# The order of one step across four engines: probabilities, products, rotations and projection

## The chip, the cores and the metric

The kernel runs on one core of a Trainium2 chip. The metric is the device time of one execution in microseconds (us), median of several runs. One core has five engines, each with its own queue of instructions: TensorE (matrix products, PE in the profile; its weight loads are PEld), VectorE (DVE), ScalarE (ACT), GpSimd (POOL) and SyncE (SP), which only starts DMAs here. The queues run in order and wait for each other on semaphores.

## What is computed

Two parts behind one another on 8 sequences of 512 tokens, 128 wide. The first is causal attention with 16 heads of 8. The second, which the change touches, has six layers of local attention (window 32, each query sees its own window's keys and the 32 before it) and a feed-forward part, each with a residual:

```
q, k, v = split(x @ Wqkv)                  # 16 heads of 64
q = l2norm(q) * qs ; k = l2norm(k) * ksc
q = q * cos * scale + rotate_half(q) * sin * scale
k = k * cos / scale + rotate_half(k) * sin / scale
sim  = q @ k2.T * 8 ; masked outside the band
out  = softmax(sim) @ v2 ; x = x + out @ Wo
x    = x + (a * gelu(gate)) @ W2           # a, gate from a layernorm of x
```

## The kernel before

The second part is `build_stage2`. A layer goes through 8 sequences, each in 8 steps (a step is one of four groups of four heads, and one half of the 512 tokens), and six steps more at the end in which the last ones drain. Steps are numbered n over the whole run. In step n each engine handles several of them at different stages, by the lags `LAG_MIX, LAG_NORM, LAG_SCORE, LAG_VALUE, LAG_WO = 1, 2, 3, 4, 5`: the sums of squares are taken for n-1, `write_qk` for n-2, scores and exponentials for n-3, the transposes and the value product for n-4, the output projection for n-5, the projection of q, k and v for n. `live` says whether a stage runs in a step, `place` gives group, half and buffer.

The order of the work is written out by hand, one `step` function for each engine, and every dependence is a semaphore (`S[...]`, counted up over the run). In one step before the change:

- TensorE (`step` under `block.tensor`): the band mask into the score banks as a product of `ident_b` and `band_b` in bf16 (L1188, waits for `norm_done` of n-3 and the exponentials of n-4), 128 small score products (L1198), transposes of the probabilities (L1178, wait for `probs_done`, written by GpSimd's `normalise`), in two steps of a sequence a feed-forward norm product (L1150, L1154), the projection of q and k into `proj_ps` (L1221 to L1223, waits for `prod_done` of n-1), V into `tr_bank` (L1233 to L1235, waits until the transposed keys are copied away), the output projection (L1246 to L1249), the value product (L1269), the norm sums (L1287, wait for `sqadd_done`).
- VectorE: `least(0)`, `least(1)` (L1043, row extremes of the scores), the copy `pt_second` of the transposed keys (L1062), `y_rest` (L1070), in one step the centring `centre` (L1014), `write_qk` (L792, two instructions; writes `qk` from `inv_norm` and `rotated`, signals `norm_done`), in one step `divide` and `scale_shift` (L1019, L1025), reciprocals (L1050, `rden_done`), and last the two products with the cosine and sine tables (L1102, L1107, `prod_done`) of this same step's projection, after its squares.
- ScalarE: copy of the transposed keys (L907), eight exponentials with their sums (L917), squares of the projection (L946), V copy (L950, from which SyncE's two moves L750 and L751 go on), `y_high` (L958), logarithm and exponential for the norms (L967, L973).
- GpSimd: the addition of the two halves of the squares (L837), `rotate(0)` and `rotate(1)` (L814, combine the two products of n-1), in one step `tokens_rest` (L827), `normalise(0)` and `normalise(1)` (L823, multiply the exponentials of n-3 by `rden`).

Of the kernel before, what the change touches and what calls it, by code (L numbers as in the profile page):

```python
# [18 lines left out]
F32 = mybir.dt.float32  # L19
# [574 lines left out]
def build_stage2(nc, d, res_sb, u_sb, out, depth):  # L594

    with ExitStack() as st:
# [29 lines left out]
        ident_b = sb("s2_ident_b", [P, P], BF16)  # L626
        band_b = sb("s2_band_b", [P, 2, NW * KEYS], BF16)
# [12 lines left out]

        sq = sb("s2_sq", [P, 2, 2, 2, TOKS])
# [155 lines left out]
        def _(pool):  # L797
# [10 lines left out]
            def step(l, s, p, first):  # L808
# [23 lines left out]
                if live(s, p, LAG_MIX, first):  # L832
# [3 lines left out]
                    own = sq[:, place(p, LAG_MIX)[2], :, :, :]  # L836
                    nc.gpsimd.tensor_tensor(own[:, :, 0, :], own[:, :, 0, :], own[:, :, 1, :], ALU.add)\  # L837
# [38 lines left out]
        def _(act):  # L876
# [16 lines left out]
            def step(l, s, p, first):  # L893
# [41 lines left out]
                if live(s, p, LAG_SCORE, first):  # L935
                    exponentials(1)
# [4 lines left out]
                if full:  # L941

                    act.wait_ge(S["proj_done"], n + 1)
                    if not (first and p < 2):
                        act.wait_ge(S["ss_done"], n - 1)
                    nc.scalar.activation(sq[:, place(p, 0)[2], :, :, :], proj_ps[:, :, :, :], ACT.Square)\  # L946
                      .then_inc(S["sq_done"], 1)

                    act.wait_ge(S["v_mm"], n + 1)
                    nc.scalar.activation(v[:, p // TILES, 2 * (p % TILES), :], tr_bank[:, :], ACT.Copy)\  # L950
                      .then_inc(S["v_done"], 1)
# [3 lines left out]

# [47 lines left out]
        def _(dve):  # L1003
            dve.wait_ge(S["const_in"], 48)
            nc.vector.tensor_copy(ident_b[:, :], ident[:, :]).then_inc(S["cast"], 1)
            nc.vector.tensor_copy(band_b[:, :, :].rearrange("p a k -> p (a k)"),
# [27 lines left out]
            def step(l, s, p, first):  # L1034
# [19 lines left out]
                if score:  # L1054
                    least(0)
                    least(1)
# [8 lines left out]
                if live(s, p, LAG_WO, first):  # L1065
                    m, par = n - LAG_WO, place(p, LAG_WO)[2]
                    dve.wait_ge(S["y_done"], m + 1)
                    if not (first and p == LAG_WO):
                        dve.wait_ge(S["wo_done"], m)
# [375 lines left out]
```

## Time and profile before

| | us |
|---|---|
| median of 3 runs | 4150.33 |
| lowest, highest | 4144.84, 4150.61 |
| the profiled execution, its own time | 4145.04 |
| its span in the trace | 4143.2 |
| TensorE busy | 3880.8 |
| ScalarE, VectorE busy | 3146.7, 3144.8 |
| GpSimd busy | 2543.9 |

The profile is one execution. The timeline gives the start and duration of each instruction, with the idle time before it and what ended it in brackets. A matrix product's end is modelled and products overlap in the pipeline, so the distance between starts says what a group costs. On VectorE too the next instruction can start slightly before the recorded end of the last.

### The profile page before, as it was taken

What the parts mean: (1) busy time and instruction counts of PE and PEld (TensorE: products, weight loads), DVE (VectorE), ACT (ScalarE), POOL (GpSimd) and SP (SyncE); (2) the same over time, 40 slices, a digit from 0 to 9 for tenths busy, and PEclk for the clock granted to TensorE, in tenths of its full rate; (3) what the DMA queues carried; (4) which work ended last, traced back from release to release, by engine and by line L of the source; (5) the groups of instructions that cost most, each with busy time, mean ns of one, the idle gap of its engine ahead of it and who ended that gap; (6) DMA issues with size and microseconds to landing.
All of it is one profiled execution on the core that took longest, in us unless ns stands there. A gap on an engine that the chain in (4) does not pass through costs nothing.

```text
span 4143.2 us, 192715 instructions
## 1 busy us (share of the span) xinstructions
PE 3880.8 (94%) x79584; PEld 3037.8 (73%) x79584; DVE 3144.8 (76%) x5678; ACT 3146.7 (76%) x10376; POOL 2543.9 (61%) x2584
## 2 busy tenths in 40 slices
PE   6888886999999999989999999999899999999998
PEld 3555554888866888848888668888488886688884
DVE  6778874888866888848888668888488886688884
ACT  5777775888865888848888658888388886588883
POOL 4766665766645666637666456666276664566660
PEclk9999998999999999999999999999999999999999
DMA  1000001111111111111111111111111111111110
GB/s 35 2 2 2 2 2 51 44 50 44 47 59 39 44 50 47 42 51 44 50 47 45 58 37 47 48 46 44 51 44 50 45 47 58 36 48 45 50 44 24
DMA packets 100984, 167.64 MB, mean 40 GB/s; under 512 B 26224, under 2 KB 33648, under 8 KB 99824
## 3 DMA queue, kind: packets, MB, share of 16 engines
q1 hardware_dynamic: 100080, 154.89, 12.7%
q8 instruction: 653, 10.70, 1.1%
q14 instruction: 251, 2.06, 0.2%
HBM read 26.13 MB, written 2.10 MB: 7 GB/s over the span
## 4 chain that ended last, share of the span: by engine, by line
PE 72%; issue 7%; POOL 3%; DVE 1%; ACT 0%; DMA 0%; SPq 0%; POOLq 0%; DVEq 0%; ACTq 0%
PE s_bank L1198 13%; PE s_bank L1269 10%; PE s_bank L1287 9%; PE s_bank L1178 6%; PE s_proj L1221 4%; PE s_proj L1222 4%; PE s_proj L1223 4%; PE s_bank L1246 2%; PE s_bank L1248 2%; PE s_bank L1249 2%; PE s_bank L1235 2%; PE s_bank L1234 2%; PE s_bank L1233 2%; PE s_bank L1188 2%; PE s_bank L1160 2%
## 5 line engine op out<-in xcount | busy, mean ns | idle before, releaser
L814 POOL TENSOR_TENSOR s_rotated<-s_rotated,s_by_sin 128x512 f32<-128x512 f32 x768 | 976.7, 1293 | 308.8 <-DVE s_by_sin L1107 308.7
L917 ACT ACTIVATE s_probs<-s_bank,s_neg_max 128x64 f32<-128x64 f32 x3072 | 900.3, 309 | 5.7 <-DVE s_neg_max L1043 5.7
L823 POOL TENSOR_TENSOR s_probs<-s_probs,s_rden 128x256 f32<-128x256 f32 x768 | 454.8, 613 | 651.1 <-DVE s_rden L1050 651.1
L1102 DVE TENSOR_TENSOR s_rotated<-s_proj,s_cos 128x1024 f32<-128x1024 f32 x384 | 469.1, 1222 | 268.1 <-ACT s_sq L946 262.6
L917 ACT ACTIVATION_READ_ACCUMULATOR s_probs<-s_bank,s_neg_max 128x1 f32 x3072 | 632.6, 206 | 0.0
L1198 PE MATMUL s_bank<-s_qk 32*32 32x64 f32 x49152 | 597.1, 224 | 10.3 <-issue 9.6
L1198 PEld LDWEIGHTS s_bank<-s_qk 32*32 32x32 f32 x49152 | 530.0, 103 | 96.8 <-issue 96.0
L792 DVE SCALAR_TENSOR_TENSOR s_qk<-s_inv_norm,s_rotated 128x512 f32<-128x512 f32 x768 | 573.5, 787 | 4.7 <-ACT s_inv_norm L973 4.5
L1221 PE MATMUL s_proj<-s_xs_high,s_w_high 128*128 128x256 f32 x1536 | 495.4, 323 | 66.6 <-POOL s_xs_rest L827 30.6
L213 POOL TENSOR_TENSOR s_probs<-s_probs,s_rden 128x384 f32<-128x384 f32 (+3 forms) x512 | 406.4, 802 | 207.6 <-DVE s_rden L406 203.8
L837 POOL TENSOR_TENSOR s_sq<-s_sq 128x512 f32<-128x512 f32 x384 | 491.8, 1281 | 59.6 <-ACT s_sq L946 59.6
L907 ACT ACTIVATE s_probs_t<-s_bank 64x512 f32<-64x512 f32 x384 | 227.1, 591 | 358.3 <-PE s_bank L1178 358.1
L1107 DVE TENSOR_TENSOR s_by_sin<-s_proj,s_sin 128x1024 f32<-128x1024 f32 x384 | 466.4, 1214 | 0.0
L946 ACT ACTIVATE s_sq<-s_proj 128x1024 f32<-128x1024 f32 x384 | 396.7, 1033 | 73.3 <-PE s_proj L1223 73.3
L1269 PE MATMUL s_bank<-s_probs_t,s_v 128*64 128x64 f32 x12288 | 451.0, 228 | 0.0
L1223 PE MATMUL s_proj<-s_xs_high,s_w_rest 128*128 128x256 f32 x1536 | 436.7, 284 | 0.0
L1222 PE MATMUL s_proj<-s_xs_rest,s_w_high 128*128 128x256 f32 x1536 | 436.1, 284 | 0.0
L1287 PE MATMUL s_bank<-s_sq,s_same_head 128*128 128x256 f32 x1536 | 435.4, 406 | 0.0
L1269 PEld LDWEIGHTS s_bank<-s_probs_t,s_v 128*64 128x64 f32 x12288 | 397.5, 140 | 51.7 <-issue 4.2
L1043 DVE TENSOR_REDUCE s_neg_max<-s_bank 128x4 f32<-128x256 f32 x768 | 291.6, 420 | 189.1 <-PE s_bank L1198 188.4
L1221 PEld LDWEIGHTS s_proj<-s_xs_high,s_w_high 128*128 128x128 f32 x1536 | 293.1, 191 | 99.9 <-issue 36.8
L295 ACT ACTIVATE s_probs<-s_bank,s_neg_max 128x384 f32<-128x384 f32 (+3 forms) x512 | 271.8, 533 | 89.4 <-DVE s_neg_max L397 85.8
(123 smaller groups left out, 8648.0 us busy)
## 6 DMA issues: line engine op xcount, KB each, us to landing
s_v<-s_v SPq DMA_DIRECT2D x384, 192.0 KB
s_v<-s_v SPq DMA_DIRECT2D x384, 64.0 KB
s_qk<-f_wqk SPq DMA_DIRECT2D x6, 1024.0 KB, 5.5
s_xs_raw<-u SPq DMA_DIRECT2D x48, 128.0 KB, 2.5
s_xf<-u SPq DMA_DIRECT2D x48, 128.0 KB, 2.4
s_xs_raw<-u SPq DMA_DIRECT2D x48, 127.8 KB, 2.8
s_xf<-u SPq DMA_DIRECT2D x48, 127.8 KB, 3.2
s_qk<-f_wv SPq DMA_DIRECT2D x6, 512.0 KB, 6.2
```

The lines of the kernel that those rows point to most:

```text
L792: last = nc.vector.scalar_tensor_tensor(qk[:, quad % 2, i, :, at:at + TOKS], by, NORM_CUT, rotated[:, par, i, :, :], ALU.min, ALU.mult)
L814: nc.gpsimd.tensor_tensor(rotated[:, par, :, half, :], rotated[:, par, :, half, :], by_sin[:, :, 1 - half, :], (ALU.subtract, ALU.add)[half])\
L837: nc.gpsimd.tensor_tensor(own[:, :, 0, :], own[:, :, 0, :], own[:, :, 1, :], ALU.add)\
L917: last = nc.scalar.activation(probs[:, par, h, b, :], score_bank[h][:, b * KEYS:(b + 1) * KEYS], ACT.Exp, scale=-1.0, bias=neg_max[:, par, ...
L1102: nc.vector.tensor_tensor(rotated[:, par, :, :, :], proj_ps[:, :, :, :], rot_cos[:, :, :, toks], ALU.mult).then_inc(S["prod_done"], 1)
L1107: nc.vector.tensor_tensor(by_sin[:, :, :, :], proj_ps[:, :, :, :], rot_sin[:, :, :, toks], ALU.mult).then_inc(S["prod_done"], 1)
L1198: last = nc.tensor.matmul(score_bank[e][to:to + WIN, w * KEYS:(w + 1) * KEYS], qk[rows, quad % 2, 0, c, WIN + at:WIN + at + WIN], qk[rows, ...
L1221: nc.tensor.matmul(proj_ps[:, i, c, :], w[0], xs_high[:, s % 2, at:at + TOKS], start=True, stop=False)
L1222: nc.tensor.matmul(proj_ps[:, i, c, :], w[0], xs_rest[:, s % 2, at:at + TOKS], start=False, stop=False)
L1223: last = nc.tensor.matmul(proj_ps[:, i, c, :], w[1], xs_high[:, s % 2, at:at + TOKS], start=False, stop=True)
L1269: last = nc.tensor.matmul(mixed[HD * h:HD * (h + 1), pair, t, :, e, :], v[:, cols, (half * NT + t) * 2 + e, at:at + HD], probs_t[:, e, t, ...
L1287: last = nc.tensor.matmul(ss_bank[:, i * TOKS:(i + 1) * TOKS], same_head[:, :], sq[:, place(p, LAG_MIX)[2], i, 0, :], start=True, stop=True)
```

## The change

All four engines' step functions are reordered; the stages and lags stay.

- TensorE: scores, transposes, feed-forward norm product, output projection, V, value product, norm sums, projection, and at the end of the step the mask for the next step's scores. The mask product is in fp32r instead of bf16 (`ident_r`, `band_r`).
- VectorE: `least(0)`, `pt_second`, `least(1)`, centring, the cosine and sine products of step n-1 (before: of step n, at the end), `write_qk`, reciprocals, `y_rest` (now of n-4, before of n-5), residual, `divide` and `scale_shift`.
- ScalarE: key copy, exponentials of bank 0, V copy, the feed-forward norm's instructions, exponentials of bank 1, `y_high`, logarithm, squares, exponential. The squares have one buffer instead of two.
- GpSimd: the addition, `tokens_rest`, both rotations, both normalisations. `tokens_rest` stood behind the rotations; the rotations wait for the products, which now come from the same step of VectorE.

The core of the diff:

```diff
@@ GpSimd
-                    pool.wait_ge(S["prod_done"], 2 * m + 2)
+                if p == XS_STEP and s < NSEQ - 1:
+                    tokens_rest(s + 1)
+                if live(s, p, LAG_MIX, first):
+                    pool.wait_ge(S["prod_done"], 2 * (n - LAG_MIX) + 2)
                     rotate(0)
                     rotate(1)
-                if p == XS_STEP and s < NSEQ - 1:
-                    tokens_rest(s + 1)
                 if live(s, p, LAG_SCORE, first):
                     normalise(0)
                     normalise(1)
@@ ScalarE
                     exponentials(0)
-                if live(s, p, LAG_SCORE, first):
-                    exponentials(1)
+                if full:
+                    act.wait_ge(S["v_mm"], n + 1)
+                    nc.scalar.activation(v[:, p // TILES, 2 * (p % TILES), :], tr_bank[:, :], ACT.Copy)\
+                      .then_inc(S["v_done"], 1)
...
+                if live(s, p, LAG_SCORE, first):
+                    exponentials(1)
...
+                if full:
+                    act.wait_ge(S["proj_done"], n + 1)
+                    if not (first and p == 0):
+                        act.wait_ge(S["ss_done"], n)
+                    nc.scalar.activation(sq[:, :, :, :], proj_ps[:, :, :, :], ACT.Square)\
+                      .then_inc(S["sq_done"], 1)
@@ VectorE
                     least(0)
-                    least(1)
...
                       .then_inc(S["pt_second"], 1)
...
+                if score:
+                    least(1)
                 if ln and p == LN_STEP + 1:
                     centre(l * NSEQ + s - 1)
+                if live(s, p, LAG_MIX, first):
+
+                    m = n - LAG_MIX
...
+                    dve.wait_ge(S["sq_done"], m + 1)
...
+                    nc.vector.tensor_tensor(rotated[:, par, :, :, :], proj_ps[:, :, :, :], rot_cos[:, :, :, toks],
+                                            ALU.mult).then_inc(S["prod_done"], 1)
...
+                    nc.vector.tensor_tensor(by_sin[:, :, :, :], proj_ps[:, :, :, :], rot_sin[:, :, :, toks],
+                                            ALU.mult).then_inc(S["prod_done"], 1)
                 if norm:
...
                     write_qk(p).then_inc(S["norm_done"], 1)
...
                 if score:
                     inverse_sum(0)
                     inverse_sum(1)
+                if live(s, p, LAG_VALUE, first):
...
+                    nc.vector.tensor_tensor(y_rest[:, :, :], y_bank[:, :].rearrange("p (a t) -> p a t", a=2),
...
+                if not first and s > 1 and p == 0:
+                    divide(l, s - 2)
+                    scale_shift(l, s - 2)
@@ TensorE
-                    pe.wait_ge(S["norm_done"], m + 1)
-                    if not (first and p == LAG_SCORE):
-                        pe.wait_ge(S["exp_done"], 2 * m)
-                    for e in range(2):
-                        nc.tensor.matmul(score_bank[e][:, 0:NW * KEYS], ident_b[:, :], band_b[:, 1 if half or e else 0, :],
-                                         start=True, stop=False, skip_group_check=True)
...
+                if full:
+                    if not (first and p == 0):
+                        pe.wait_ge(S["prod_done"], 2 * n)
+                    quad, half, _ = place(p, 0)
...
+                if live(s, p, LAG_SCORE - 1, first):
+
+                    half = place(p, LAG_SCORE - 1)[1]
+                    pe.wait_ge(S["norm_done"], n + 1 - LAG_SCORE + 1)
+                    if not (first and p == LAG_SCORE - 1):
+                        pe.wait_ge(S["exp_done"], 2 * (n + 1 - LAG_SCORE))
+                    for e in range(2):
+                        nc.tensor.matmul(score_bank[e][:, 0:NW * KEYS], ident_r[:, :], band_r[:, 1 if half or e else 0, :],
+                                         start=True, stop=False, skip_group_check=True)
```

## Rows read from the trace of the kernel before

**Rows 1.** Page, part 1: busy us, share of span, instructions of each engine

```profile
PE 3880.8 (94%) x79584; PEld 3037.8 (73%) x79584; DVE 3144.8 (76%) x5678; ACT 3146.7 (76%) x10376; POOL 2543.9 (61%) x2584
```

**Rows 2.** Timeline, TensorE: start us, us, engine, line, operation, count, idle before

```profile
1934.65 1.15 PE L1269 MATMUL s_bank<-s_probs_t,s_v 128*64 128x64 f32 x32
...
1936.70 0.38 PE L1188 MATMUL s_bank<-s_band_b,s_ident_b 128*128 128x256 bf16 x2
1937.01 1.48 PE L1198 MATMUL s_bank<-s_qk 32*32 32x64 f32 x128
1938.48 0.65 PE L1178 MATMUL s_bank<-s_ident,s_probs 128*128 128x128 f32 x4
1938.89 0.36 PE L1221 MATMUL s_proj<-s_xs_high,s_w_high 128*128 128x256 f32 x1
...
1940.40 0.39 PE L1233 MATMUL s_bank<-s_w_high,s_xs_high 128*128 128x512 f32 x1
...
1941.88 1.15 PE L1269 MATMUL s_bank<-s_probs_t,s_v 128*64 128x64 f32 x32
...
1954.64 0.30 PE L1198 MATMUL s_bank<-s_qk 32*32 32x64 f32 x3 [0.80 <-issue]
```

**Rows 3.** Timeline, GpSimd: normalisations of the same step in two neighbouring sequences

```profile
1920.18 1.19 POOL L823 TENSOR_TENSOR s_probs<-s_probs,s_rden 128x256 f32<-128x256 f32 x2 [1.35 <-DVE s_rden L1050]
...
1981.31 1.19 POOL L823 TENSOR_TENSOR s_probs<-s_probs,s_rden 128x256 f32<-128x256 f32 x2 [1.32 <-DVE s_rden L1050]
```

**Rows 4.** Timeline, GpSimd, in a plain step

```profile
1942.17 1.18 POOL L823 TENSOR_TENSOR s_probs<-s_probs,s_rden 128x256 f32<-128x256 f32 x2 [1.32 <-DVE s_rden L1050]
...
1945.54 2.50 POOL L814 TENSOR_TENSOR s_rotated<-s_rotated,s_by_sin 128x512 f32<-128x512 f32 x2 [0.95 <-DVE s_by_sin L1107]
```

**Rows 5.** Timeline, VectorE, in the same step

```profile
1939.24 0.69 DVE L1062 COPY s_probs_t<-s_bank 64x512 f32<-64x512 f32 x1
1939.97 0.69 DVE L1070 TENSOR_TENSOR s_y_rest<-s_bank,s_y_high 128x512 fp32r<-128x512 f32 x1
1940.58 1.42 DVE L792 SCALAR_TENSOR_TENSOR s_qk<-s_inv_norm,s_rotated 128x512 f32<-128x512 f32 x2
...
1943.10 1.23 DVE L1102 TENSOR_TENSOR s_rotated<-s_proj,s_cos 128x1024 f32<-128x1024 f32 x1 [0.73 <-ACT s_sq L946]
1944.24 1.22 DVE L1107 TENSOR_TENSOR s_by_sin<-s_proj,s_sin 128x1024 f32<-128x1024 f32 x1
1945.72 0.76 DVE L1043 TENSOR_REDUCE s_neg_max<-s_bank 128x4 f32<-128x256 f32 x2 [0.27 <-PE s_bank L1198]
```

**Rows 6.** Timeline, VectorE and GpSimd at once, start of the first layer

```profile
724.58 2.46 DVE L792 SCALAR_TENSOR_TENSOR s_qk<-s_inv_norm,s_rotated 128x512 f32<-128x512 f32 x2 [1.15 <-ACT s_inv_norm L973]
724.75 1.74 POOL L814 TENSOR_TENSOR s_rotated<-s_rotated,s_by_sin 128x512 f32<-128x512 f32 x1
726.44 1.72 POOL L837 TENSOR_TENSOR s_sq<-s_sq 128x512 f32<-128x512 f32 x1
...
736.63 2.98 POOL L814 TENSOR_TENSOR s_rotated<-s_rotated,s_by_sin 128x512 f32<-128x512 f32 x2
737.05 3.11 DVE L792 SCALAR_TENSOR_TENSOR s_qk<-s_inv_norm,s_rotated 128x512 f32<-128x512 f32 x2
```

**Rows 7.** Timeline, from a normalisation to the copy of the keys, first layer

```profile
734.26 1.19 POOL L823 TENSOR_TENSOR s_probs<-s_probs,s_rden 128x256 f32<-128x256 f32 x2
735.58 0.65 PE L1178 MATMUL s_bank<-s_ident,s_probs 128*128 128x128 f32 x4 [0.51 <-POOL s_probs L823]
736.33 0.69 DVE L1062 COPY s_probs_t<-s_bank 64x512 f32<-64x512 f32 x1
```

**Rows 8.** Waits over the span: engine, line, waited for, us, times, longest

```profile
PE s_bank L1246 <- DVE s_y_rest L1070: 40.4, 24, 1.8
```

**Rows 9.** Windows: us, busy of PE PEld DVE ACT POOL, PEclk, DMA, GB/s

```profile
1765.00:1767.50 2.50, 0.82 (x6) 0.61 (x7) 2.44 (x5) 1.81 (x10) 0.00 (x0) 1.00 0.00 0
1767.50:1770.00 2.50, 2.50 (x36) 2.28 (x37) 1.10 (x4) 1.12 (x8) 1.18 (x2) 0.55 0.03 7
```

More of the change, by code:

```diff
@@ L1064, in step @@
                       .then_inc(S["pt_second"], 1)
[L1065 to L1069, printed above, removed]
-                    nc.vector.tensor_tensor(y_rest[:, :, :], y_bank[:, :].rearrange("p (a t) -> p a t", a=2),
-                                            y_high[:, par, :, :].bitcast(F32), ALU.subtract).then_inc(S["y_rest"], 1)
+                if score:
+                    least(1)
                 if ln and p == LN_STEP + 1:
                     centre(l * NSEQ + s - 1)
+                if live(s, p, LAG_MIX, first):
+                    m = n - LAG_MIX
+                    _, half, par = place(p, LAG_MIX)
+                    toks = slice(half * TOKS, (half + 1) * TOKS)
+                    dve.wait_ge(S["sq_done"], m + 1)
+                    if not (first and p < LAG_MIX + 2):
+                        dve.wait_ge(S["norm_done"], m - 1)
+                    nc.vector.tensor_tensor(rotated[:, par, :, :, :], proj_ps[:, :, :, :], rot_cos[:, :, :, toks],
+                                            ALU.mult).then_inc(S["prod_done"], 1)
+                    if not (first and p == LAG_MIX):
+                        dve.wait_ge(S["add_done"], 2 * m)
+                    nc.vector.tensor_tensor(by_sin[:, :, :, :], proj_ps[:, :, :, :], rot_sin[:, :, :, toks],
+                                            ALU.mult).then_inc(S["prod_done"], 1)
                 if norm:
@@ L1081, in step @@
                     write_qk(p).then_inc(S["norm_done"], 1)
-                if not first and s > 1 and p == 0:
-                    divide(l, s - 2)
-                    scale_shift(l, s - 2)
                 if score:
@@ L1087, in step @@
                     inverse_sum(1)
+                if live(s, p, LAG_VALUE, first):
+                    m, par = n - LAG_VALUE, place(p, LAG_VALUE)[2]
+                    dve.wait_ge(S["y_done"], m + 1)
+                    if not (first and p == LAG_VALUE):
+                        dve.wait_ge(S["wo_done"], m)
+                    nc.vector.tensor_tensor(y_rest[:, :, :], y_bank[:, :].rearrange("p (a t) -> p a t", a=2),
+                                            y_high[:, par, :, :].bitcast(F32), ALU.subtract).then_inc(S["y_rest"], 1)
                 if not first and p == WO_STEP - 1:
@@ L1287, in step @@
                         last = nc.tensor.matmul(ss_bank[:, i * TOKS:(i + 1) * TOKS], same_head[:, :],
-                                                sq[:, place(p, LAG_MIX)[2], i, 0, :], start=True, stop=True)
+                                                sq[:, i, 0, :], start=True, stop=True)
                     last.then_inc(S["ss_done"], 1)
+                if full:
+                    if not (first and p == 0):
+                        pe.wait_ge(S["prod_done"], 2 * n)
+                    quad, half, _ = place(p, 0)
+                    at = WIN + half * TOKS
+                    for i in range(2):
+                        for c in range(2):
+                            w = [part[:, quad, 2 * i + c, :] for part in wqk]
+                            nc.tensor.matmul(proj_ps[:, i, c, :], w[0], xs_high[:, s % 2, at:at + TOKS], start=True, stop=False)
+                            nc.tensor.matmul(proj_ps[:, i, c, :], w[0], xs_rest[:, s % 2, at:at + TOKS], start=False, stop=False)
+                            last = nc.tensor.matmul(proj_ps[:, i, c, :], w[1], xs_high[:, s % 2, at:at + TOKS],
+                                                    start=False, stop=True)
+                    last.then_inc(S["proj_done"], 1)
+                if live(s, p, LAG_SCORE - 1, first):
[6 more added lines that the diff above has]
+                                         start=True, stop=False, skip_group_check=True)
                 if s == NSEQ and p == 0:
```

71 lines of the change are left out of this document (17 added, 54 removed).

## The prediction

> **What bounds the kernel now.** I read the engine shares of the page first [rows 1]: TensorE is busy 94% of the span, the next engines 76%. Then TensorE's timeline over one plain step of the six-layer part [rows 2]: the groups follow each other without an idle piece, value products (with the norm sums behind them) 2.05 us, mask 0.31, scores 1.47, transposes 0.41, projection 1.51, V and output projection together 1.48. The sum is 7.23 us, which is the distance between two value products. A sequence of eight steps takes 61.13 us, read from two normalisations of the same step of neighbouring sequences [rows 3]; eight plain steps would be 57.8, and the rest is the two feed-forward norm products, an instruction pause in the scores (0.80 us in the one shown, [rows 2]) and small waits. So TensorE's own work is the bound, and the other engines have slack in each step: GpSimd needs two rotations, two normalisations and one addition, and stands idle between them [rows 4].
>
> Why the slack is usable today: VectorE makes the two products with the cosine and sine tables last in its step, GpSimd rotates at the start of the next one, and the normalisation waits only for the reciprocals in the middle of VectorE's step. From there to the transposes that need it there is most of a TensorE step.
>
> **What the change does to these waits.** No product, exponential or copy is added or taken away, apart from the mask going from bf16 to fp32r. All the rest is order, so the sum is made from the loops which the new order closes. I write VectorE's step from the start of the cosine product, at 0.
>
> In the new order VectorE's step is: first reduction, copy of the transposed keys (waits for the transposes), second reduction, cosine product, sine product, `write_qk`, reciprocals, `y_rest`. GpSimd rotates only when both products are done, and normalises after both rotations. TensorE transposes those probabilities in the very next step, behind scores whose mask (now at the end of the step before) waits for `write_qk`. Both ways back to the copy of the keys, and so to the next cosine product, lie within one step.
>
> Way A, through GpSimd:
> - Cosine to sine 1.14, sine product 1.22 [rows 5]: products done at 2.36. GpSimd starts 0.08 later, at 2.44 (the sine of 1944.24 ends at 1945.46, the rotations start at 1945.54, [rows 4, 5]).
> - The two rotations. Undisturbed a pair takes 2.50 [rows 4]. Now `write_qk` follows the sine product directly on VectorE, so the two run at the same time. Today the rotations meet it mainly at the start of a layer, and there each is held up by the other [rows 6]: where `write_qk` began 0.17 before the second rotation, that rotation took 1.74 and the addition behind it 1.72, and the two instructions of `write_qk` 2.46, against 1.42 in a plain step [rows 5] (that one still meets the end of a rotation). The start distance from rotation to addition is 1.69. The new order gives the same pattern (`write_qk` begins at about 2.28, GpSimd at 2.44), so I take 2 x 1.69 and the rotations end at 5.82. Bounds for the pair: 2.50 undisturbed, 3.38 as taken.
> - Normalisations 1.19, then 0.13 until TensorE's transposes start (734.26 + 1.19 = 735.45, start 735.58, [rows 7]): 7.14.
> - Transposes to the copy 0.75 (735.58 to 736.33, [rows 7]), copy to the next VectorE instruction 0.73 (1939.24 to 1939.97, [rows 5]), second reduction 0.36 (half of the pair's 0.76, less a little overlap, [rows 5]): 8.98, say 8.97. This is the next cosine product.
>
> The 0.73 was a choice: the next pair of instructions on VectorE starts only 0.61 apart although both last 0.69 [rows 5]. The copy writes the lower 64 partitions only, the others all. The Trainium skill ("VectorE: DVE Perf Modes", section "Two Vector instructions with no wait between them") states that an instruction whose output starts in another group of 32 partitions than the last one's is held until everything earlier on VectorE is done. By that rule the 0.73 holds in the new order also; without it the loop would be 0.1 shorter, about 40 us over the kernel.
>
> Way B, through VectorE and TensorE: `write_qk` from 2.28 for 2.46 [rows 6], to 4.74; about 0.08 to TensorE; mask 0.31 and scores 1.47 [rows 2]: 6.6. TensorE then waits about half a microsecond for the probabilities, so A decides.
>
> TensorE's own way in that step: transposes at 7.14 - 8.97 = -1.83, output projection until about -0.65 (an estimate, 0.78 of the 1.48), then V waits for the copy of the keys (-1.08 + 0.69 + 0.08 = -0.3), V until 0.4, value products and norm sums 2.05 until 2.45, projection (products done 2.44) until 3.96, then it waits until 4.82 for `write_qk`. So TensorE idles about 0.3, 0.9 and 0.5 us per step. The fp32r mask is covered by the last of these: two fp32r products of 256 columns cost 0.25 by the projection's rate (1.51 for twelve, [rows 2]) and at most some 0.6 with their first weight load, against 0.31 for bf16; up to 0.4 more is hidden, without the cover it would be some 100 us. ScalarE's square now follows the projection and has from 3.96 to 8.97; the V copy moves forward between the exponentials, so SP's two value moves start earlier in the step, and nobody is queued behind them. The moved subtraction of token rests on GpSimd stands before the rotations, in a stretch where it waits for the products anyway: nothing.
>
> **The sum.** A plain step goes from 7.23 to 8.97. Steps that differ, per sequence: the centring stands before the cosine product in one step, 0.6 by its neighbour of the same shape [rows 5]; the division at the sequence's first step reads two SBUF tensors while the normalisations want to start, between 0 and 0.69, I take 0.4; of the 0.80 pause half a microsecond is covered by TensorE's wait, 0.36 remains. The two norm products are covered by TensorE's idle time. A sequence becomes 8 x 8.97 + 1.36 = 73.1, against 61.13, or 1.50 per step. The loop is closed from about the fourth step of a layer, so I count 60 of 64 steps in six layers: 360 x 1.50 = 540. At the layers' ends the new order has `y_rest` ready a step earlier: the 40.4 us that TensorE waits for it [rows 8] go, but one or two steps there get the slower rotations; I take 20 off. The profiled execution took 4145 us (its span 4143 and 2 around it), so it would be 4665; the median of before lies 5 above its profiled execution, so I put 4670.
>
> GpSimd and VectorE holding each other is the dearest term: 0.88 of the 1.74. The Trainium skill ("GPSIMD Engine Reference", section "Key points") says that GpSimd shares its SBUF interfaces with VectorE and contends with VectorE instructions that have two SBUF inputs. `write_qk` is such an instruction, the products (one input from PSUM) are not; for `write_qk` the rows agree [rows 6]. By that rule alone, with no row to price it, the step would be 8.1 plus something unknown.
>
> **Rivals.**
> - The rotations are held up once or not at all: `write_qk` may slip between two of them. Once: 8.5 per step, 4145 + 45 x (8 x 8.51 + 1.36 - 61.13) - 20 = 4500. Not at all: 8.1 per step, 4350. For it: each rotation undisturbed is 1.25. Against: every overlap of the two in the trace shows it.
> - GpSimd gets in first. Then `write_qk` takes as in the other row of [rows 6], where it began 0.42 after the rotations and ended 3.53 after their start: 2.44 + 3.53 = 5.97. Way B then gives 5.97 + 0.08 + 1.78 = 7.83 for the transposes, 9.67 per step, about 4920. Against: `write_qk` is VectorE's next instruction, and GpSimd needs 0.08 to react.
> - TensorE's clock drops. In [rows 9] TensorE was busy 0.82 of 2.5 us, and in the stretch behind it the granted clock was 0.55, close to the lower of its two levels (1.2 of 2.4 GHz). In the new step no single idle piece is longer than 0.9 us; if the clock fell for a part of the steps, TensorE's 7.2 us would grow past the loop there: 4800 to 5100.
> - Not slower. One mechanism: the loop through GpSimd stays shorter than TensorE's 7.23, so TensorE stays the bound and the new order only hides the norm products' 0.5 to 0.9 us and VectorE's waits better; some 58.7 per sequence, 4035. It decides as soon as A sums to less than 7.23. Without any hold-up A is still 8.1, and 7.23 is missed by 0.9; one whole piece of it (the rotations ahead of the normalisation) would have to be off the path.
> - The change does nothing: would need the order of queues not to matter; TensorE's groups then still add up to 7.23, 4150.
>
> **Chances.** Forecast with its own range 4590 to 4740: 65%. Held up less: 15%. GpSimd first: 8%. Clock: 7%. Not slower: 3%, unchanged: 2%. The range takes the forecast's own and reaches into the lighter hold-up below and the heavier cases above: 4480 to 4830. About 0.2% is what a measurement of this kernel can tell from no change; faster 0.03, same 0.02, slower 0.95.
>
> **What would show it.** In the changed profile: rotations of about 1.7 us each and `write_qk` of about 1.2 each; GpSimd's wait for the reciprocals gone, its wait for the sine product over 2 us in each step; the transposes waiting for GpSimd's probabilities some 0.5 us in nearly each step, and the mask waiting for `write_qk`; TensorE's busy share near 83%. A plain step shorter than 8 us, or transposes that don't wait, would make it wrong; a mask that waits longest would mean that B decides, not A.

## The result, and the profile after

The changed kernel takes 4669.4 us (median of four, 4666.7 to 4675.6) against 4147.6 (4140.7 to 4150.6) before: 1.126 times the time, with a 95% interval of 1.124 to 1.128. The profiled execution took 4675.6 us, its span 4673.8 against 4143.2, so 530.6 us are to be found.

The page of the kernel after: busy time of each engine, TensorE's granted clock by slice, the chain of work that ended last, and three groups (busy us, mean ns | idle time ahead of them and its releaser).

```profile
PE 4009.9 (86%) x79584; PEld 3063.8 (66%) x79584; DVE 3432.3 (73%) x5678; ACT 3155.2 (68%) x10376; POOL 2844.8 (61%) x2584
...
PEclk9999989999999999999999999999999999999999
...
POOL 40%; issue 32%; PE 7%; DVE 5%; ACT 1%; POOLq 0%; DVEq 0%; DMA 0%; SPq 0%; ACTq 0%
...
L813 POOL TENSOR_TENSOR s_rotated<-s_rotated,s_by_sin 128x512 f32<-128x512 f32 x768 | 1283.8, 1691 | 1155.7 <-DVE s_by_sin L1075 1155.7
...
L791 DVE SCALAR_TENSOR_TENSOR s_qk<-s_inv_norm,s_rotated 128x512 f32<-128x512 f32 x768 | 906.4, 1221 | 0.0
```

Against [rows 1] VectorE is busy 287 us and GpSimd 301 us longer, with the same number of instructions. Two groups account for it: `write_qk` (L791, L792 before) went from a mean of 787 to 1221 ns, 768 x 0.434 = 333 us, and the rotations (L813, L814 before) from 1293 to 1691 ns, 306 us. Other groups of VectorE fell by 46 us. TensorE, 94% busy before, is at 86% with a full clock, and the chain that ended last runs through GpSimd (its "issue" is time in which the engine waited for nothing that the profile shows).

Where that happens is seen in the timeline of one plain step (start us, us, engine, line, operation, count, idle before and its releaser). The rows of all engines are sorted by start; the second fence shows single records that the first one has merged.

```profile
2202.97 1.21 DVE L1071 TENSOR_TENSOR s_rotated<-s_proj,s_cos 128x1024 f32<-128x1024 f32 x1
2204.10 1.21 DVE L1075 TENSOR_TENSOR s_by_sin<-s_proj,s_sin 128x1024 f32<-128x1024 f32 x1
2205.23 2.38 DVE L791 SCALAR_TENSOR_TENSOR s_qk<-s_inv_norm,s_rotated 128x512 f32<-128x512 f32 x2
2205.39 3.37 POOL L813 TENSOR_TENSOR s_rotated<-s_rotated,s_by_sin 128x512 f32<-128x512 f32 x2 [3.50 <-DVE s_by_sin L1075]
2207.67 0.51 PE L1285 MATMUL s_bank<-s_band_r,s_ident_r 128*128 128x256 f32 x2 [0.48 <-DVE s_qk L791]
2208.11 1.48 PE L1186 MATMUL s_bank<-s_qk 32*32 32x64 f32 x128
2208.72 1.19 POOL L822 TENSOR_TENSOR s_probs<-s_probs,s_rden 128x256 f32<-128x256 f32 x2
2210.03 0.65 PE L1172 MATMUL s_bank<-s_ident,s_probs 128*128 128x128 f32 x4 [0.45 <-POOL s_probs L822]
2210.79 0.70 DVE L1056 COPY s_probs_t<-s_bank 64x512 f32<-64x512 f32 x1 [0.82 <-PE s_bank L1172]
2211.52 0.42 DVE L1038 TENSOR_REDUCE s_neg_max<-s_bank 128x4 f32<-128x256 f32 x1
2211.59 0.47 PE L1223 MATMUL s_bank<-s_w_high,s_xs_high 128*128 128x512 f32 x1 [0.21 <-ACT s_probs_t L906]
2211.86 1.21 DVE L1071 TENSOR_TENSOR s_rotated<-s_proj,s_cos 128x1024 f32<-128x1024 f32 x1
```

```profile
2205.39 1.68 POOL L813 TENSOR_TENSOR s_rotated<-s_rotated,s_by_sin 128x512 f32<-128x512 f32 x1 [3.50 <-DVE s_by_sin L1075]
...
2205.83 1.79 DVE L791 SCALAR_TENSOR_TENSOR s_qk<-s_inv_norm,s_rotated 128x512 f32<-128x512 f32 x1
...
2206.91 0.28 PE L1275 MATMUL s_proj<-s_xs_high,s_w_rest 128*128 128x256 f32 x1
```

Read it as one closed path: cosine product 2202.97, sine product to 2205.31, rotations to 2208.76, normalisations to 2209.91, transposes 2210.03, copy of the keys 2210.79, second reduction 2211.52, next cosine product 2211.86. From cosine to cosine that is 8.89 us, against 7.23 in [rows 2]. In the copy of the keys VectorE waits 0.82 for the transposes, those 0.45 for GpSimd, and GpSimd for nobody once the products are there.

The waits of the kernel after (total us, times, longest), the lines that carry the argument:

```profile
POOL s_rotated L813 <- DVE s_by_sin L1075: 1155.7, 384, 3.8
...
PE s_bank L1172 <- POOL s_probs L822: 183.7, 360, 1.9
PE s_bank L1285 <- DVE s_qk L791: 165.8, 328, 2.5
...
POOL s_probs L822 <- DVE s_rden L1045: 63.8, 18, 6.3
```

Before, GpSimd's long wait was that for the reciprocals (the brackets of [rows 3, 4]). It has all but gone; a wait for the sine product, 3.0 us per step, stands in its place. The transposes wait 0.51 us in 360 of 384 steps, and so does the mask, in 328.

The sum of the whole comes out of this step. Most sequences take 72.25 us: eight steps of 8.88, 0.59 more in the step with the centring, 0.62 more in that with the division. Sixteen single steps in the six layers are 0.1 to 0.7 longer than their like, so the average is 72.4. From the first to the last cosine product a layer takes 563.4 us against 470.2 on average, which makes 560 more in six layers; outside of these the kernel is 29 shorter. 560 - 29 = 531, the difference of the spans.

### The profile page after: what moved, and what is told of

Its sections match the earlier page's. It is cut to its first block, busy times and chain, and to the rows that moved or that the text cites. A ratio compares the mean times of both kernels' runs of the same rounds, so it can differ in the third digit from the quotient of the medians.

```text
span 4673.8 us, 192781 instructions
## 1 busy us (share of the span) xinstructions
PE 4009.9 (86%) x79584; PEld 3063.8 (66%) x79584; DVE 3432.3 (73%) x5678; ACT 3155.2 (68%) x10376; POOL 2844.8 (61%) x2584
## 4 chain that ended last, share of the span: by engine, by line
POOL 40%; issue 32%; PE 7%; DVE 5%; ACT 1%; POOLq 0%; DVEq 0%; DMA 0%; SPq 0%; ACTq 0%
POOL s_rotated L813 21%; POOL s_probs L822 9%; POOL s_sq L835 8%; PE s_bank L1154 2%; DVE s_rotated L1071 2%; DVE s_by_sin L1075 2%; PE s_bank L1172 1%; PE s_bank L1309 1%; POOL s_xs_rest L826 1%; PE s_proj L1154 1%; DVE s_neg_max L1038 1%; ACT s_probs L916 0%; PE s_bank L1186 0%; DVE s_qk L791 0%; DVE s_xa L1020 0%
## 5 line engine op out<-in xcount | busy, mean ns | idle before, releaser
L813 POOL TENSOR_TENSOR s_rotated<-s_rotated,s_by_sin 128x512 f32<-128x512 f32 x768 | 1283.8, 1691 | 1155.7 <-DVE s_by_sin L1075 1155.7
L791 DVE SCALAR_TENSOR_TENSOR s_qk<-s_inv_norm,s_rotated 128x512 f32<-128x512 f32 x768 | 906.4, 1221 | 0.0
L1038 DVE TENSOR_REDUCE s_neg_max<-s_bank 128x4 f32<-128x256 f32 x768 | 324.7, 423 | 435.0 <-PE s_bank L1186 423.3
L1186 PE MATMUL s_bank<-s_qk 32*32 32x64 f32 x49152 | 572.6, 224 | 14.1 <-issue 13.8
L1186 PEld LDWEIGHTS s_bank<-s_qk 32*32 32x32 f32 x49152 | 508.0, 103 | 73.0 <-issue 21.5
L822 POOL TENSOR_TENSOR s_probs<-s_probs,s_rden 128x256 f32<-128x256 f32 x768 | 480.2, 644 | 64.3 <-DVE s_rden L1045 63.8
L1056 DVE COPY s_probs_t<-s_bank 64x512 f32<-64x512 f32 x384 | 266.8, 695 | 307.4 <-PE s_bank L1172 307.4
L1172 PE MATMUL s_bank<-s_ident,s_probs 128*128 128x128 f32 x1536 | 251.2, 286 | 184.1 <-POOL s_probs L822 183.7
```

The lines of the kernel that those rows point to most:

```text
L791: last = nc.vector.scalar_tensor_tensor(qk[:, quad % 2, i, :, at:at + TOKS], by, NORM_CUT, rotated[:, par, i, :, :], ALU.min, ALU.mult)
L813: nc.gpsimd.tensor_tensor(rotated[:, par, :, half, :], rotated[:, par, :, half, :], by_sin[:, :, 1 - half, :], (ALU.subtract, ALU.add)[half])\
L822: nc.gpsimd.tensor_tensor(part, part, by, ALU.mult).then_inc(S["probs_done"], 1)
L1186: last = nc.tensor.matmul(score_bank[e][to:to + WIN, w * KEYS:(w + 1) * KEYS], qk[rows, quad % 2, 0, c, WIN + at:WIN + at + WIN], qk[rows, ...
```

## The experiments

The theory (A in the expectations) is the prediction's: the loop through GpSimd sets the step, with two rotations of 1.69 on it, and these are so long because `write_qk` and the rotations hold each other up. The rivals are that the hold-up lies beside the path, that the loop through `write_qk` decides (way B), that TensorE's new order of groups or the fp32r mask costs the time, and that the clock does.

### One rotation moved behind the normalisations

```diff
                     rotate(0)
-                    rotate(1)
                 if live(s, p, LAG_SCORE, first):
                     normalise(0)
                     normalise(1)
+                if live(s, p, LAG_MIX, first):
+                    rotate(1)
```

> The changed kernel with one rotation in front of GpSimd's two normalisations and one behind them. Theory A (the loop goes through GpSimd: products, both rotations held up by write_qk, normalisations, transposes): the second rotation's 1.65 us leaves the way to the transposes, and the way through write_qk, mask and scores ends last instead. From the cosine product: write_qk ends at 4.6, mask and scores 0.44 + 1.48 behind 0.1, transposes at 6.6, next cosine product 1.83 later: 8.45 us per step instead of 8.88, about 4510 us. Theory B (write_qk's way decides already): 8.9 per step, no change, 4670. Theory C (TensorE's own work and clock under the new order): no change, 4670.

4504.1 us, 1.087 times before (1.085 to 1.089). Its timeline of a plain step:

```profile
2202.22 0.50 PE L1286 MATMUL s_bank<-s_band_r,s_ident_r 128*128 128x256 f32 x2 [0.46 <-DVE s_qk L791]
...
2204.15 0.65 PE L1173 MATMUL s_bank<-s_ident,s_probs 128*128 128x128 f32 x4
...
2204.91 0.70 DVE L1057 COPY s_probs_t<-s_bank 64x512 f32<-64x512 f32 x1 [0.38 <-PE s_bank L1173]
...
2205.98 1.22 DVE L1072 TENSOR_TENSOR s_rotated<-s_proj,s_cos 128x1024 f32<-128x1024 f32 x1
...
2208.24 2.38 DVE L791 SCALAR_TENSOR_TENSOR s_qk<-s_inv_norm,s_rotated 128x512 f32<-128x512 f32 x2
2208.40 1.67 POOL L813 TENSOR_TENSOR s_rotated<-s_rotated,s_by_sin 128x512 f32<-128x512 f32 x1 [2.41 <-DVE s_by_sin L1076]
...
2210.68 0.50 PE L1286 MATMUL s_bank<-s_band_r,s_ident_r 128*128 128x256 f32 x2 [0.46 <-DVE s_qk L791]
```

The transposes no longer wait, and still the step takes 8.46. The path now goes the other way round: mask to transposes 1.93, to the copy 0.76, to the cosine product 1.07, to `write_qk` 2.26, which lasts 2.38 (its first instruction is over after 0.68 as it is undisturbed, its second takes 1.78 and ends behind the one rotation that is left there), and 0.06 to the mask. One rotation off the path gave 0.42 of its 1.69; then way B decides.

### Both rotations behind the normalisations

```diff
+                if live(s, p, LAG_SCORE, first):
+                    normalise(0)
+                    normalise(1)
                 if live(s, p, LAG_MIX, first):
...
                     rotate(1)
-                if live(s, p, LAG_SCORE, first):
-                    normalise(0)
-                    normalise(1)
```

> The changed kernel with both normalisations in front of the wait for the products and of both rotations on GpSimd; nothing else is moved. Theory A: rotations no longer stand between products and transposes, and since the normalisations wait for the reciprocals behind write_qk, the rotations start only after write_qk has ended, so neither holds up the other: write_qk back to about 1.3 us, rotations to 1.25 each. The longest loop left goes through the projection: products done 2.42, projection 1.5, mask 0.44, scores 1.48, then 1.83 to the next cosine product: 7.7 us per step, about 4240 us. Theory B: the hold-up is gone too, 7.7 or less. Theory C: TensorE does the same work in the same order, so little changes, 4600 to 4670.

4286.4 us, 1.035 times before (1.033 to 1.037); plain steps of 7.69 (the two cosine products below), the steps with the feed-forward norm 8.0 to 8.5. From timeline and groups:

```profile
2205.79 0.47 PE L1223 MATMUL s_bank<-s_w_high,s_xs_high 128*128 128x512 f32 x1 [0.36 <-DVE s_probs_t L1056]
...
2221.93 1.22 DVE L1071 TENSOR_TENSOR s_rotated<-s_proj,s_cos 128x1024 f32<-128x1024 f32 x1
...
2229.62 1.21 DVE L1071 TENSOR_TENSOR s_rotated<-s_proj,s_cos 128x1024 f32<-128x1024 f32 x1
```

```profile
L791 DVE SCALAR_TENSOR_TENSOR s_qk<-s_inv_norm,s_rotated 128x512 f32<-128x512 f32 x768 | 499.6, 692 | 0.0
...
L813 POOL TENSOR_TENSOR s_rotated<-s_rotated,s_by_sin 128x512 f32<-128x512 f32 x768 | 975.1, 1291 | 13.4 <-DVE s_by_sin L1075 13.4
```

The position of the rotations alone is worth 383 of the 522 us. As they wait here for products that are long done, they start after `write_qk` has ended, and both have their undisturbed length again, 1291 and 692 ns. What is left above 7.23 is mainly TensorE's wait of 0.36 for the copy of the keys ahead of V: before, the projection stood between transposes and V and covered that copy. 7.23 + 0.36 = 7.59. By the starts of the groups the other 0.1 lies in V (0.87 instead of 0.70) and the projection (1.61 instead of 1.51), less 0.19 at the norm sums.

### The hold-up by itself, from either side

First `write_qk` writes 16 of its 256 columns (the rest of q and k is not written); the order is that of the changed kernel.

```diff
-                by = inv_norm[:, par, i, :].unsqueeze(1).to_broadcast([P, 2, TOKS])
-                last = nc.vector.scalar_tensor_tensor(qk[:, quad % 2, i, :, at:at + TOKS], by, NORM_CUT,
-                                                      rotated[:, par, i, :, :], ALU.min, ALU.mult)
+                by = inv_norm[:, par, i, 0:16].unsqueeze(1).to_broadcast([P, 2, 16])
+                last = nc.vector.scalar_tensor_tensor(qk[:, quad % 2, i, :, at:at + 16], by, NORM_CUT,
+                                                      rotated[:, par, i, :, 0:16], ALU.min, ALU.mult)
```

> The changed kernel with write_qk cut to 16 of 256 columns (the rest of the queries and keys isn't written, so the output differs). Nothing holds up the rotations for long. Theory A: the rotations take 2.5 to 2.7 for the pair instead of 3.35, the loop through GpSimd stays the longest: 8.0 to 8.2 us per step, about 4370 to 4430 us. Theory B: the loop through write_qk shrinks to that through the projection, 7.7 us per step, 4240.

4385.7 us, 1.058 times before (1.056 to 1.061). Two sine products one step apart, and the rotations between them:

```profile
2201.55 1.21 DVE L1075 TENSOR_TENSOR s_by_sin<-s_proj,s_sin 128x1024 f32<-128x1024 f32 x1
...
2202.85 2.52 POOL L813 TENSOR_TENSOR s_rotated<-s_rotated,s_by_sin 128x512 f32<-128x512 f32 x2 [3.14 <-DVE s_by_sin L1075]
...
2209.60 1.21 DVE L1075 TENSOR_TENSOR s_by_sin<-s_proj,s_sin 128x1024 f32<-128x1024 f32 x1
```

The pair of rotations takes 2.52 instead of 3.37, and the step 8.05 instead of 8.88: 0.85 off the rotations, 0.83 off the step. The hold-up lies on the path with its whole length; without it the loop through GpSimd is still 0.8 longer than TensorE's 7.23.

Then the rotations take 16 of their 256 columns, and `write_qk` all of them:

```diff
-                    nc.gpsimd.tensor_tensor(rotated[:, par, :, half, :], rotated[:, par, :, half, :],
-                                            by_sin[:, :, 1 - half, :], (ALU.subtract, ALU.add)[half])\
+                    nc.gpsimd.tensor_tensor(rotated[:, par, :, half, 0:16], rotated[:, par, :, half, 0:16],
+                                            by_sin[:, :, 1 - half, 0:16], (ALU.subtract, ALU.add)[half])\
```

> The changed kernel with the two rotations cut to 16 of 256 columns (the rest isn't rotated, so the output differs). Theory A: write_qk takes about 1.3 us, the normalisations follow the reciprocals, the loop through the projection is left: 7.7 us per step, about 4240 us, as with the normalisations first. Theory B: the same, since write_qk is no longer held up. Theory C: TensorE's work is unchanged, so 4600 to 4670. Together with the two others this gives the price of the rotations' length and of the hold-up.

4285.6 us, 1.034 times before (1.032 to 1.037), the same as with both rotations behind:

```profile
2216.37 1.34 DVE L791 SCALAR_TENSOR_TENSOR s_qk<-s_inv_norm,s_rotated 128x512 f32<-128x512 f32 x2
2216.53 1.29 POOL L813 TENSOR_TENSOR s_rotated<-s_rotated,s_by_sin 128x32 f32<-128x32 f32 x2 [3.51 <-DVE s_by_sin L1075]
...
2222.95 1.22 DVE L1071 TENSOR_TENSOR s_rotated<-s_proj,s_cos 128x1024 f32<-128x1024 f32 x1
...
2230.64 1.22 DVE L1071 TENSOR_TENSOR s_rotated<-s_proj,s_cos 128x1024 f32<-128x1024 f32 x1
```

`write_qk` is back at 1.34, the step at 7.69. Two quite different ways of taking the rotations off the path end at the same floor, so that floor belongs to the rest of the order, not to GpSimd.

### The mask in bf16

```diff
-        ident_r = sb("s2_ident_r", [P, P], F32R)
-        band_r = sb("s2_band_r", [P, 2, NW * KEYS], F32R)
+        ident_b = sb("s2_ident_b", [P, P], BF16)
+        band_b = sb("s2_band_b", [P, 2, NW * KEYS], BF16)
```

(and the same names in the casts and in the product)

> The changed kernel with the mask product in bf16 again, still at the end of the step. In the changed kernel mask to scores takes 0.44 us and TensorE then waits 0.45 us for the probabilities. Theory A (the loop through GpSimd decides): the 0.1 us that bf16 may save is covered by that wait: no change, 4669 within 10. Theory C (TensorE's own work decides): up to 0.13 per step less, about 4620.

4668.4 us, 1.126 times before (1.124 to 1.129): no difference. TensorE's busy time on its page falls from 4009.9 to 3974.7, and the kernel's end doesn't move. The fp32r mask isn't dear uncovered either: with both rotations behind, where mostly nothing waits in front of the scores, the distance from mask to scores is 0.32 with fp32r, against 0.31 for bf16 in [rows 2].

### TensorE's groups in the order of before, the rest as changed

```diff
+                    pe.wait_ge(S["norm_done"], m + 1)
...
+                    for e in range(2):
+                        nc.tensor.matmul(score_bank[e][:, 0:NW * KEYS], ident_r[:, :], band_r[:, 1 if half or e else 0, :],
+                                         start=True, stop=False, skip_group_check=True)
...
                     (ffn_mean if p == LN_STEP + 1 else ffn_var)(l * NSEQ + s - 1)
+                if full:
...
+                            last = nc.tensor.matmul(proj_ps[:, i, c, :], w[1], xs_high[:, s % 2, at:at + TOKS],
+                                                    start=False, stop=True)
+                    last.then_inc(S["proj_done"], 1)
```

(mask, scores, transposes, norm product, projection, V, output projection, value product, norm sums)

> The changed kernel with TensorE's groups back in the order of before (mask first, projection behind the transposes); VectorE, ScalarE and GpSimd as changed. Theory A: the projection now waits for products that VectorE makes only after the copy of the keys, and all the rest of TensorE's step stands behind it: 1.83 from transposes to cosine product, 2.42 to the products' end, projection 1.5, V and output projection 1.5, value products and norm sums 2.05, mask 0.3, scores 1.5: 11.1 us per step, about 5500 us. So TensorE's new order isn't what costs, it belongs to VectorE's. Theory C (the new order of TensorE's groups costs the time): back to 7.3 to 7.6 per step, 4150 to 4250.

6255.5 us, 1.510 times before (1.506 to 1.513). The direction was right, the size not. The page's clock row; four cosine products; then the projection's start in one of the longer steps and in the step of 11.09, and two windows around the first of them (us, busy of PE PEld DVE ACT POOL, PEclk, DMA, GB/s):

```profile
PEclk9999777878877778878788878788788879787879
```

```profile
3005.36 1.21 DVE L1071 TENSOR_TENSOR s_rotated<-s_proj,s_cos 128x1024 f32<-128x1024 f32 x1
3018.99 1.21 DVE L1071 TENSOR_TENSOR s_rotated<-s_proj,s_cos 128x1024 f32<-128x1024 f32 x1
...
3046.94 1.22 DVE L1071 TENSOR_TENSOR s_rotated<-s_proj,s_cos 128x1024 f32<-128x1024 f32 x1
3058.03 1.21 DVE L1071 TENSOR_TENSOR s_rotated<-s_proj,s_cos 128x1024 f32<-128x1024 f32 x1
```

```profile
3007.76 0.58 PE L1215 MATMUL s_proj<-s_xs_high,s_w_high 128*128 128x256 f32 x1 [3.58 <-DVE s_by_sin L1075]
```

```profile
3049.34 0.39 PE L1215 MATMUL s_proj<-s_xs_high,s_w_high 128*128 128x256 f32 x1 [3.31 <-DVE s_by_sin L1075]
```

```profile
3004.00:3008.00 4.00, 0.42 (x3) 0.24 (x2) 3.68 (x5) 2.34 (x11) 2.39 (x3) 0.84 0.00 0
3008.00:3012.00 4.00, 4.00 (x17) 3.71 (x18) 2.08 (x3) 0.00 (x0) 3.70 (x3) 0.50 0.02 4
```

A step is 11.09 (3046.94 to 3058.03), as summed, where the clock stays up, and 13.63 (3005.36 to 3018.99) where it doesn't; the median of all is 13.5. In the longer one TensorE idles 3.58 us in one piece, since the projection stands early and waits for the products; behind it the granted clock is 0.50, the lower of its two levels, for the next 4 us, and the products of the projection start 0.21 apart instead of 0.12. This is not so behind every such piece: the step of 11.09 has one of 3.31, and behind it the clock is 1.00 (3049 to 3053). So TensorE's new order is not what the change loses by. It is what keeps the loop at 8.9: with the projection late and the mask at the end the products' wait is hidden.

### Three tries at a version that beats before

From the version with both rotations behind, the second reduction moved behind the two products:

```diff
-                if score:
-                    least(1)
                 if ln and p == LN_STEP + 1:
...
                                             ALU.mult).then_inc(S["prod_done"], 1)
+                if score:
+                    least(1)
                 if norm:
```

> The kernel with the normalisations in front, and VectorE's second reduction moved behind the two products. With the normalisations in front a plain step took 7.69 us. If the loop through products, projection, mask and scores decides there, it loses the reduction's 0.34: 7.4 per step, about 4180 us. If TensorE's own groups do (7.23, about 0.1 more around the mask, and 0.36 in which V waits for the copy of the keys, since only the output projection stands between transposes and V now), nothing changes: 4286 within 20.

4343.8 us, 1.049 times before (1.046 to 1.051). The plain step stays at 7.69, so TensorE's groups with the wait ahead of V decide it; the kernel is still 57 us longer. The greater part of that lies in the steps with the centring (8.4 to 8.8 on average) and with the division (8.1 to 8.6); which wait makes it was not followed up.

Then the norm sums between output projection and V, to cover that wait; the sine product in two buffers, so that GpSimd rotates those of the step before; squares right after the exponentials; the mask in bf16:

```diff
+                if live(s, p, LAG_MIX, first) and not (full and not first and p in (LN_STEP + 1, LN_STEP + 2)):
+                    norm_sums()
                 if full:
...
-        by_sin = sb("s2_by_sin", [P, 2, 2, TOKS])
+        by_sin = sb("s2_by_sin", [P, 2, 2, 2, TOKS])
...
+                if live(s, p, LAG_NORM, first):
+                    pool.wait_ge(S["prod_done"], 2 * (n - LAG_NORM) + 2)
+                    rotate(0)
+                    rotate(1)
```

> As the last one, with the norm sums between output projection and V (outside the steps with a feed-forward norm product), so that V no longer waits; for that GpSimd does the addition first, then the rotations of the step before, then the normalisations, VectorE's sine product has two buffers, ScalarE's squares stand directly behind the exponentials, and the mask is in bf16. If TensorE's own groups decide, V's wait of 0.36 goes: about 7.3 per plain step, and with the two feed-forward norm products some 60.5 to 61 per sequence as before: 4130 to 4190 us. If a loop over the other engines still decides, 7.5 to 7.7 per step, 4230 to 4290.

4409.4 us, 1.065 times before (1.063 to 1.067). Neither of the two. A line of its waits names a new one:

```profile
DVE s_y_rest L1093 <- ACT s_y_high L955: 650.8, 383, 2.9
```

ScalarE's square stands ahead of `y_high` and waits for the projection; `y_rest` waits 1.7 us in each step, and everything behind it on VectorE too. With the squares behind `y_high`:

```diff
-                if full:
-                    act.wait_ge(S["proj_done"], n + 1)
...
                       .then_inc(S["y_done"], 1)
+                if full:
+                    act.wait_ge(S["proj_done"], n + 1)
```

> As v3, with ScalarE's squares behind y_high instead of in front of it. In v3 a plain step took 7.63 us, because y_high, behind the squares, made y_rest late: VectorE waited 1.63 us for it, and the output projection, now first behind the transposes, waited for y_rest. If that is what held v3, a plain step falls to 7.25 to 7.4, TensorE's own 7.23, and the total to 4250 to 4320 us (the steps with a feed-forward norm or its division, 8.2 to 9.7 us in v3, may stay long). If another loop holds, 7.6 remains and 4400.

4311.5 us, 1.041 times before (1.039 to 1.043): that wait falls to 121.5 us and the plain step to 7.42, but the steps with the centring and the division take 8.6 to 8.7 on average, and single steps over 10. No version came below before. In that kernel TensorE's 7.23 stand without an idle piece in the plain step of [rows 2]. So with the same groups there is little to win in such a step, and more in the steps that differ; this is argued, no run shows it.

Not tried: the fp32r mask in the kernel of before, and the scores waiting for `write_qk` with the mask put ahead of that wait.

## Why the prediction came out

The forecast was 4670 us, measured are 4669.4. The mechanism was the right one, but a hit this close is luck: the terms were off by up to 35 us each and cancelled in part. They go like this.

- Loop through GpSimd: summed 8.97, measured 8.88 to 8.89. Term by term: products to rotations 2.44 summed, 2.42 measured; rotations 3.38, 3.33 to the first normalisation; normalisations and start of the transposes 1.32, 1.31; to the copy 0.75, 0.76; to the reduction 0.73, 0.73; to the cosine product 0.36, 0.34. The term taken from far away, the hold-up at the start of the first layer [rows 6], was the right one to take: the new order repeats that row's pattern in each step (`write_qk` 0.16 ahead of the rotations, 0.17 there).
- The 0.73 between copy and reduction could have been 0.61. The row above has 2210.79 to 2211.52, and the reduction starts 0.03 after the copy's recorded end, where others start up to 0.1 ahead of such an end. The prediction misread one thing here: the copy doesn't write the lower 64 partitions but those from 64 to 127 (`probs_t[KEYS:P, ...]`, with `KEYS` 64), so its output starts elsewhere than the next one's. The rule of the Trainium skill that was named for it ("VectorE: DVE Perf Modes", section "Two Vector instructions with no wait between them") needs this different start, and agrees with the trace here.
- Way B was given as the one that waits (6.6 against 7.14 at the transposes). Taking one rotation off the path made it decide, at 8.46, and the transposes' wait of 0.45 went to nothing. So the second way is 0.42 behind the first, where 0.5 had been summed.
- TensorE's idle pieces: 0.3, 0.9 and 0.5 summed; the brackets show 0.21 ahead of V, 0.48 ahead of the mask and 0.45 ahead of the transposes. The first two read short since a bracket begins at the modelled end of the product before. Ahead of the mask the last product starts at 2206.91 and the next could have followed 0.12 later, so 0.64 is idle; in the same way 0.37 is ahead of V (last product 2211.10). The middle piece was the one summed too long.
- The share of TensorE was put near 83%, it is 86%. The same work was assumed. 35 us more come from the fp32r mask (4009.9 against 3974.7 with bf16), the rest of the 129 us mostly from records that last longer behind a wait (V's first product 0.47, 0.39 in [rows 2], and the mask's first). By that run the first costs no time; the second lies in the waits above.
- The fp32r mask was called up to some 100 us dear without cover. That term was too high: 0.32 against 0.31 where it isn't covered.
- Sequence and count: 73.1 was forecast, 72.25 measured in most and 72.4 on average (the step 0.7 less in eight, the division 0.62 instead of 0.4, nothing of the 0.36 that was to remain of the pause in the scores). The pause was counted in every sequence from the one row that shows it. It is not in every one: the page of before has 9.6 us of such idle time at the scores in the whole span, 0.2 per sequence. The sequence read in [rows 3] holds that pause, so its 61.13 is long; by the cosine products it is 60.7 on average. 12.0 per sequence became 11.7, 13 us less over 45 sequences. But the loop closes from the third step of a layer on, where the steps of before are still short, and six layers lose as much as 48 sequences: 35 more. The ends gave back 29 instead of 20. So 520 forecast and 531 found, in the profiled execution, with misses that cancel in part.
- The rivals. Held up less, GpSimd first: the rows show the order `write_qk`, rotation, `write_qk`, rotation in each plain step; the means of 1691 and 1221 ns leave no room for either. The clock: 0.9 and more in all slices but one. It did fall where TensorE waits in one long piece, in the kernel with the old order of groups; so the rival named something real that doesn't act here, where the idle pieces are 0.37 to 0.64 us. Not slower: would have needed the rotations off the path; with both off it is still 3.5% slower, by the wait ahead of V and by the steps with the feed-forward norm.

The dearest term, the hold-up, was put at 0.88 of a step; without it the step is 0.83 shorter. Of the 522 us, by the runs: 284 go when `write_qk` hardly holds the rotations, 383 when the rotations stand behind the normalisations (the hold-up goes with them), and 139 remain with the rest of the order.

## What to carry to other kernels

When the order of a step is changed, write down the loops that close within one step on each engine's queue, and sum each from starts, not from busy times; the longest of them is the new step, however free its engines are. Look early in the trace, at the start and the end of loops, for the overlap that the new order will make normal: its price may stand there in a single row. A producer that was ready a step ahead is worth more than a wait that looks long on an engine with slack.

## What the runs showed of the hardware

- VectorE and GpSimd don't slow each other here, they take turns by whole instructions. In the changed kernel the first `write_qk` runs alone, the rotation of 2205.39 lasts 1.68 instead of 1.29, the second `write_qk`, recorded from 2205.83 on, ends only 0.55 after that rotation's end (2207.07), while alone it takes 0.69; then the second rotation runs. The four together take from 2205.23 to 2208.76, 3.53 us, close to their undisturbed lengths in a row (1.28 + 2.50 = 3.78, less some overlap of ends and starts). The rotations cut to 16 columns show it once more: a pair that meets `write_qk` lasts 1.29 (2216.53 above), about as long as `write_qk` itself with its 1.34, and a pair at the start of a layer that doesn't meet it lasts 0.46. The prediction had priced this without knowing that it is a turn. The Trainium skill ("SBUF — State Buffer", section "SBUF: two separate sides") says that a GpSimd instruction which reads SBUF and a VectorE instruction with two SBUF inputs exclude each other for a whole instruction; the rows agree.

```profile
1315.11 0.46 POOL L813 TENSOR_TENSOR s_rotated<-s_rotated,s_by_sin 128x32 f32<-128x32 f32 x2 [1.13 <-DVE s_by_sin L1075]
```

- An instruction with one tensor from SBUF was held too: the scale and shift of the feed-forward norm (L1020), 0.55 us in most steps of the kernel before, beside two rotations in the kernel with the norm sums moved:

```profile
2208.64 3.14 POOL L813 TENSOR_TENSOR s_rotated<-s_rotated,s_by_sin 128x512 f32<-128x512 f32 x2
```

```profile
2209.34 1.31 DVE L1020 TENSOR_SCALAR s_xa<-s_xc,s_vec 128x512 f32<-128x512 f32 x1
```

- The products that read one operand from PSUM are not held: 1.19 to 1.23 us in every kernel. In the kernel before, the cosine product of 1943.10 [rows 5] lasts 1.23 beside GpSimd's addition, which keeps its length too:

```profile
1943.31 1.28 POOL L837 TENSOR_TENSOR s_sq<-s_sq 128x512 f32<-128x512 f32 x1
```

- The division, with two operands from SBUF, is held in the changed kernel, and holds the normalisations in turn:

```profile
2244.34 1.03 DVE L1014 TENSOR_TENSOR s_xc<-s_xc,s_rstd 128x512 f32<-128x512 f32 x1
```

```profile
2244.78 1.81 POOL L822 TENSOR_TENSOR s_probs<-s_probs,s_rden 128x256 f32<-128x256 f32 x2
```

  Alone the one takes 0.68 and the other 1.18; the 0.63 by which the normalisations are longer is about the 0.62 of the division's step.
- With TensorE's order of before, a step with one idle piece of 3.58 us was followed by 4 us at a granted clock of 0.50 and lasted 13.63 us; one with a piece of 3.31 us kept 1.00 and lasted 11.09. Three pieces of 0.37 to 0.64 us in 8.9 left the clock up (0.989 on average).
